# Three PE transposes per step replaced by DMA transposes, and the step reordered, in a delay-attention and LoRA kernel

## The chip, the cores and the metric

The kernel runs on one core of one Trainium2 chip. The metric is the device time of one execution in microseconds. One execution was recorded by the hardware profiler.

## What is computed

The reference makes a state-space kernel `h` of 64 channels by 128 rows by 1024 positions (`_L0_tok_ref`), and then works on each channel (a tile of 128 rows by 1024) in two residual stages. Cut to what matters:

```
f = rfft(xh);  corr = irfft(f * conj(f), n=L)          # xh = layernorm(h), each row of 1024
weights, delay = top_k(corr, 6)
delays_agg = sum(roll of xh by each delay * softmax(weights))
h = h + delays_agg
...
base  = x @ W_org.T                                    # x = layernorm(h)
coeffs = softmax(keys . (Wq mean(x)) / sqrt(128))      # 8 experts, per channel
delta = sum_e coeffs_e * (x @ lora_down_e) @ lora_up_e # rank 64 each
h = h + base + delta
```

Shapes: rows of L = 1024, 64 x 128 of them; `W_org` 1024x1024, `lora_down` 8x1024x64, `lora_up` 8x64x1024.

## The kernel before

`tables` and `generate` build the constants and write `h` to DRAM (`k_rows`). `tower`, from L590, does the rest, and the change is in it alone. It works channel by channel through a software pipeline: in step i, five channels are in work at once. In the code `has(r, u, 3)` marks work for channel i+3, and so on. Sixty of the steps run in a hardware loop (`steps`, L684), two per turn. The order on each engine is the order of the code of its `step` function, written by hand, and engines meet by counting semaphores (`upto`).

- Channel i+3: SP has loaded the row tile `kt`. VectorE takes statistics (L957), POOL makes 1/sigma (L796), ACT normalizes to `xn` (L859). VectorE (L1027 to L1034) and POOL (L802, L814, L815) fold `xn` by its symmetry into `fo`, four parts of 256. SP writes `kt` twice in a row to DRAM (`k_twice`, L752), so that a delayed row is one contiguous read.
- Channel i+2: TensorE turns `fo` by eight 128x128 transposes into PSUM `tr` (L1138). ACT copies it to f16 as the high part `foT[:, 0]` (L838), and VectorE subtracts to get the low part (L978). Each product is made of three f16 products (`PASSES`), high by high, high by low and low by high. `forward` (L1103) is a cosine and sine transform, 24 products of 256 columns. ACT squares it (`sq`, L868), POOL adds the squares (`pw`, L808), and four transposes (L1161), ACT (L876) and VectorE (L930) make `pT`. `backward` (L1111) gives the correlation. ACT copies half of it (`osb`, L890), VectorE forms `cb` (L1039), and takes the largest values and their places (L1042 to L1067). The event `vals_ready` follows.
- Channel i+1: POOL adds the row base to the delays and issues five indirect DMAs (L787, L790), each of which gathers 128 delayed rows. ACT makes the softmax weights' exponentials (L829) and the starting value of `x2` (L851) from `kb`, a copy of the row tile that SP loads (L744). VectorE adds the five gathered tiles, each with its weight (L1009), takes statistics, ACT normalizes to `x2n` (L886). Eight transposes (L1182), ACT (L896) and VectorE (L1049) make `xT`.
- Channel i: `down_product` (L1079) is 24 products of 512 columns. VectorE sums `xT` over rows (L942), weights it by the keys (`sc`, L949), TensorE averages over the rows (`mean`, L1141), VectorE and ACT make a softmax of it, and VectorE scales the LoRA row: `hs` (L991). Four transposes (L1158), ACT (L872) and VectorE (L926) make `hT`. `base` (L1086, 48 products of 512 columns) and `lora_up` (L1094, 24) add into PSUM `acc`.
- Channel i-1: VectorE adds `acc` to `x2` (L938), and SP stores it (L739).

`low_parts` (L923) stands between the fourth and the fifth gathered sum. PSUM `tr` is shared by all four kinds of transpose. In the first three steps the weights are split into high and low parts in between (L863, L880, L833 on ACT, L983, L1001, L1022 on VectorE).

## Time and profile before

| | |
|---|---|
| median of 3 runs | 2172.6 us (2168.28 to 2173.11) |
| the profiled execution's own time | 2169.25 us |
| its span, first to last instruction | 2167.4 us |
| mean granted TensorE clock | 0.978 |
| busy: TensorE (PE) | 1928.2 us, 89% |
| busy: VectorE (DVE) | 1853.5 us, 86% |
| busy: POOL, ACT | 828.6 us and 796.6 us |
| moved by DMA | 394.80 MB, mean 182 GB/s |

Times are microseconds unless marked ns. PE is TensorE's matrix product, PEld its weight load, DVE VectorE, ACT ScalarE, POOL GpSimd, SP the engine that issues the plain DMAs. The product loop of the tower begins at 340.9 us of the span with the first `down_product`, and the last one begins at 2141.5; before it the constants and `h` are made. A busy share is an average over stages; what bounds a stage is read from the waits in it. Busy times of products are modelled at their ends, and overlap a little.

### The profile page before, as it was taken

What the parts mean: (1) busy time and instruction counts of PE and PEld (TensorE: products, weight loads), DVE (VectorE), ACT (ScalarE), POOL (GpSimd) and SP (SyncE); (2) the same over time, 40 slices, a digit from 0 to 9 for tenths busy, and PEclk for the clock granted to TensorE, in tenths of its full rate; (3) what the DMA queues carried; (4) which work ended last, traced back from release to release, by engine and by line L of the source; (5) the groups of instructions that cost most, each with busy time, mean ns of one, the idle gap of its engine ahead of it and who ended that gap; (6) DMA issues with size and microseconds to landing.
All of it is one profiled execution on the core that took longest, in us unless ns stands there. A gap on an engine that the chain in (4) does not pass through costs nothing.

```text
span 2167.4 us, 32865 instructions
## 1 busy us (share of the span) xinstructions
PE 1928.2 (89%) x10644; PEld 1115.5 (51%) x10644; DVE 1853.5 (86%) x3587; ACT 796.6 (37%) x1435; POOL 828.6 (38%) x913
## 2 busy tenths in 40 slices
PE   0467537999999999999999999999999999999998
PEld 0455423555555555555555555555555555555553
DVE  8999758888888888888888888888888888888874
ACT  6699832332333323333233332233323333233321
POOL 3000042444444444444444444444444444444431
PEclk9999858999999999999999999999999999999999
DMA  5277764555555545555555545555555555555542
GB/s 217 86 217 230 208 237 165 185 190 188 174 194 192 173 177 177 181 194 191 187 174 194 188 168 181 180 183 194 184 185 183 194 186 170 180 180 185 184 156 78
DMA packets 120071, 394.80 MB, mean 182 GB/s; under 512 B 12272, under 2 KB 12656, under 8 KB 119920
## 3 DMA queue, kind: packets, MB, share of 16 engines
q1 hardware_dynamic: 73968, 226.73, 29.3%
q0 software_dynamic: 46080, 167.79, 24.2%
q8 instruction: 11, 0.18, 0.0%
q14 instruction: 12, 0.10, 0.0%
HBM read 260.25 MB, written 134.22 MB: 182 GB/s over the span
## 4 chain that ended last, share of the span: by engine, by line
PE 31%; DVE 28%; DVEq 11%; issue 6%; POOL 5%; ACT 4%; DMA 2%; POOLq 0%; ACTq 0%
DVE x L1009 11%; PE acc L1086 11%; PE hps L1079 7%; PE acc L1094 4%; PE fe L1103 4%; PE tr L1117 3%; POOL pw L808 3%; DVEq L1011 2%; DVE st L914 2%; DVE x L938 2%; DVEq L916 2%; DMA gb<-k_twice,idx 2%; DVEq L1052 2%; DVE foT L978 2%; PE fe L1111 2%
## 5 line engine op out<-in xcount | busy, mean ns | idle before, releaser
L1086 PE MATMUL acc<-w,xT 128*128 128x512 f16 x3072 | 693.8, 379 | 0.0
L1009 DVE SCALAR_TENSOR_TENSOR x<-gb,wfac,x 128x1024 f32<-128x1024 f32 x320 | 521.3, 1629 | 27.8 <-DMA gb<-k_twice,idx 14.0
L1086 PEld LDWEIGHTS acc<-w,xT 128*128 128x128 f16 x3072 | 301.0, 99 | 320.0
L790 POOL DMA_INDIRECT gb<-k_twice,idx x320 | 307.8, 962 | 154.2 <-issue 154.2
L1094 PE MATMUL acc<-u,hT 128*128 128x512 f16 x1536 | 352.2, 379 | 1.9 <-DVE u L1022 1.0
L1079 PE MATMUL hps<-d,xT 128*128 128x512 f16 x1536 | 344.7, 381 | 9.9 <-DVE xT L1049 9.9
L1079 PEld LDWEIGHTS hps<-d,xT 128*128 128x128 f16 x1536 | 145.7, 98 | 204.0 <-DVE xT L1049 33.5
L1094 PEld LDWEIGHTS acc<-u,hT 128*128 128x128 f16 x1536 | 149.9, 98 | 156.6 <-DVE hT L926 1.4
L886 ACT ACTIVATE x2n<-x,n 128x1024 f32<-128x1024 f32 x64 | 79.4, 1240 | 382.2 <-POOL n L820 382.2
L582 PE MATMUL ps_k<-wav,wp 128*128 128x256 f32 x512 | 130.6, 419 | 77.9 <-DVE wp L566 77.9
L1103 PE MATMUL fe<-fwd,foT 128*128 128x256 f16 x1536 | 181.5, 276 | 10.4 <-DVE foT L978 9.7
L787 POOL TENSOR_TENSOR idx<-lag,rowbase 128x5 uint32<-128x5 uint32 x64 | 12.3, 193 | 448.3 <-DVEq L1067 448.3
L1103 PEld LDWEIGHTS fe<-fwd,foT 128*128 128x128 f16 x1536 | 149.3, 99 | 50.6 <-issue 14.6
L838 ACT ACTIVATE foT<-tr 128x1024 f16<-128x1024 f32 x64 | 65.5, 1023 | 271.2 <-PE tr L1117 271.2
L582 PEld LDWEIGHTS ps_k<-wav,wp 128*128 128x128 f32 x512 | 107.2, 212 | 101.0 <-ACT kst L522 54.0
L808 POOL TENSOR_TENSOR pw<-sq 128x512 f32<-128x512 f32 x64 | 113.3, 1771 | 78.9 <-ACT sq L868 78.9
L802 POOL TENSOR_TENSOR odd<-xn 128x511 f32<-128x511 f32 x64 | 98.9, 1545 | 99.4 <-ACT xn L859 99.4
L818 POOL TENSOR_TENSOR n<-c,mhalf 128x1 f32<-128x1 f32 x64 | 35.2, 550 | 250.3 <-DVEq L921 250.3
L531 ACT ACTIVATE pr<-wb,s2b 128x64 f32<-128x64 f32 x512 | 123.8, 335 | 14.8 <-DVE s2b L548 14.8
L814 POOL TENSOR_TENSOR fo<-odd 128x256 f32<-128x256 f32 x64 | 107.3, 1677 | 0.1
L938 DVE SCALAR_TENSOR_TENSOR x<-acc,scale,x 128x1024 f32<-128x1024 f32 x64 | 82.1, 1284 | 27.9 <-issue 16.2
L1111 PE MATMUL fe<-inv,pT 128*128 128x258 f16 x768 | 97.8, 277 | 8.5 <-DVE pT L930 8.5
(186 smaller groups left out, 2609.0 us busy)
## 6 DMA issues: line engine op xcount, KB each, us to landing
k_twice<-kt SPq DMA_DIRECT2D x128, 512.0 KB, 3.5
k_rows<-kst SPq DMA_DIRECT2D x64, 512.0 KB, 6.4
kt<-k_rows SPq DMA_DIRECT2D x64, 512.0 KB, 3.2
kb<-k_rows SPq DMA_DIRECT2D x64, 512.0 KB, 6.4
out<-x SPq DMA_DIRECT2D x64, 512.0 KB, 3.3
gb<-k_twice,idx POOLq DMA_INDIRECT x320, 7.2
wa<-in_w_re SPq DMA_DIRECT2D x16, 256.0 KB, 2.8
wb<-in_w_im SPq DMA_DIRECT2D x16, 256.0 KB, 3.0
```

Of the source, the lines that this page charges most:

```text
L531: last = nc.scalar.activation(pr[:, u, j, k], wb[:, u, j], ACT.Copy, scale=s2b[:, u, j, k:k + 1])
L582: last = nc.tensor.matmul(ps[:, j, q * PART:(q + 1) * PART], wp[:, u, j, 2 * q:2 * q + 2].rearrange("p a c -> p (a c)"), wav[:, u, j], sta ...
L790: G.indirect_dma_start(gb[:, s], None, twice[(u + 1) % 2], bass.IndirectOffsetOnAxis(ap=idx[:, s:s + 1], axis=0)).then_inc(gathered[s], 16)
L808: G.tensor_tensor(pw[:, :], sq[:, 0], sq[:, 1], ALU.add).then_inc(S["p_ready"], 1)
L814: G.tensor_tensor(fo[:, a, 2], lo, hi, ALU.subtract).then_inc(S["fold_odd"], 1)
L938: stt(x2[:, t], acc[:, :, :].rearrange("p a b -> p (a b)"), scale[:, 3:4], x2[:, t], ALU.mult, ALU.add).then_inc(S["out_ready"], 1)
L1009: last = stt(x2[:, t], gb[:, s], wf[:, t, s:s + 1], x2[:, t], ALU.mult, ALU.add)
L1079: m = mm(hps[:, :], x[:, a, c], d16[:, b, c], start=first, stop=last)
L1086: m = mm(acc[:, o], x[:, a, c], w16[:, b, c, o * 512:(o + 1) * 512], start=c == 0 and (a, b) == (0, 0), stop=False, skip_group_check=True)
L1094: m = mm(acc[:, o], hT[:, a, c], u16[:, b, c, o * 512:(o + 1) * 512], start=False, stop=c == RC - 1 and a == 1, skip_group_check=True)
L1103: m = mm(fe[:, part // 2, (part % 2) * Q:(part % 2 + 1) * Q], foT[:, a, 2 * part + c], fwd[:, b, 2 * part + c], start=c == 0 and (a, b) == ...
L1111: m = mm(fe[:, part, 0:MS], pT[:, a, 2 * part + c], inv[:, b, 2 * part + c], start=c == 0 and (a, b) == (0, 0), stop=c == 1 and a == 1)
```

## The change

All of it is in `tower`.

- `fo`, `pw` and `hs` are no longer transposed by TensorE. Each is first halved in SBUF: ACT copies it to f16 (`fh[:, 0]`, `ph[:, 0]`, `hh[:, 0]`) and VectorE subtracts that from it to get the low part. Then one DMA with transposition, issued by SP, turns both halves into `foT`, `pT` and `hT`: 128 x 2048 f16 for the fold, 128 x 1024 for each of the others.
- TensorE's step now is: `forward`, `down_product`, half of `base`, `backward`, the other half of `base`, the transposes of `x2n`, all of `lora_up`, and `mean` for the next channel.
- The fold of channel i+3 is halved and turned at the end of its own step. The index, the gathers, the exponentials, the weights and the starting sum of channel i+2 also move to the end of that step, and the five gathered sums of VectorE follow in the next one. They add into a tile of their own, `part_sum`, and the last one writes `x2`. `kb` is loaded a step earlier.
- `xsum` and `sc` are made at the end of the step, right behind the low part of `xT`, and VectorE's next step begins with the maximum of `mean`. `nk`, a copy of two numbers, goes.
- The low parts of the weights are made one step earlier in the first steps.

SP's order in a step becomes: load `kt`, store `out`, turn power, write `k_twice` twice, turn LoRA row, turn fold, load `kb`.

The diff, cut to its core (moved lines that stay as they are have been left out):

```diff
@@ SP @@
                 if has(r, u, 2):
-                    if has(r, u, 1):
-                        sp.wait_ge(S["acc0_done"], gone_need)
-                    sp.dma_start(kb[:, :], k_rows[bass.ds(row2, H), :]).then_inc(base_loaded[t2], 16)
+                    sp.wait_ge(S["p_lo"], p_need)
+                    sp.sem_inc(source_ready, 1)
+                    sp.dma_start(pT[:, :, :, :].rearrange("p a c h -> p (a c) h"),
+                                 ph[:, :, :].rearrange("p a f -> p (a f)"), transpose=True).then_inc(S["p_turned"], 16)
...
                         sp.dma_start(copies[t3][copy], kt[:, t3]).then_inc(doubled[t3], 16)
+                if has(r, u, 0):
+                    sp.wait_ge(S["h_lo"], h_need)
+                    sp.sem_inc(source_ready, 1)
+                    sp.dma_start(hT[:, :, :, :].rearrange("p a c h -> p (a c) h"),
+                                 hh[:, :, :].rearrange("p a f -> p (a f)"), transpose=True).then_inc(S["h_turned"], 16)
+                if has(r, u, 3):
+                    sp.wait_ge(S["fold_lo"], fold_need)
+                    sp.sem_inc(source_ready, 1)
+                    sp.dma_start(foT[:, :, :, :].rearrange("p a c h -> p (a c) h"),
+                                 fh[:, :, :].rearrange("p a f -> p (a f)"), transpose=True).then_inc(S["fold_turned"], 16)
+                if has(r, u, 3):
+                    if has(r, u, 2):
+                        sp.wait_ge(S["acc0_done"], init_need)
+                    sp.dma_start(kb[:, :], k_rows[bass.ds(row3, H), :]).then_inc(base_loaded[t3], 16)
@@ POOL: order now n1, pw, odd, fo, n2, and then @@
+                if has(r, u, 2):
...
+                    dma_upto(pool, doubled, r, u, 2, 32)
+                    upto(pool, "x2_ready", r, u, 1)
+                    upto(pool, "vals_ready", r, u, 2)
+                    G.tensor_tensor(idx[:, :], lag[:, :], rowbase[:, :].broadcast_to([P, GATHERS]), ALU.add)
+                    pool.drain()
+                    for s in range(GATHERS):
+                        G.indirect_dma_start(gb[:, s], None, twice[u % 2],
+                                             bass.IndirectOffsetOnAxis(ap=idx[:, s:s + 1], axis=0)).then_inc(gathered[s], 16)
@@ ACT: order now ex8, sq, xn, ph, hh, x2n, osb, fh, e6, xT, part_sum @@
-                    A(foT[:, 0].rearrange("p c h -> p (c h)"), tr[:, :, :].rearrange("p a b -> p (a b)"), ACT.Copy)\
-                        .then_inc(S["foT_hi"], 1)
-                    A(hT[:, 0].rearrange("p c h -> p (c h)"), tr[:, 1], ACT.Copy).then_inc(S["hT_hi"], 1)
-                    A(pT[:, 0].rearrange("p c h -> p (c h)"), tr[:, 0], ACT.Copy).then_inc(S["pT_hi"], 1)
+                    upto(act, "p_turned", r, u, 1, 16)
+                    upto(act, "p_ready", r, u, 2)
+                    A(ph[:, 0], pw[:, :], ACT.Copy).then_inc(S["p_hi"], 1)
+                    upto(act, "h_turned", r, u, -1, 16)
+                    upto(act, "hs_ready", r, u, 0)
+                    A(hh[:, 0], hs[:, :], ACT.Copy).then_inc(S["h_hi"], 1)
+                    upto(act, "fold_turned", r, u, 2, 16)
+                    upto(act, "fold_odd", r, u, 3, 2)
+                    upto(act, "even_folded", r, u, 3)
+                    A(fh[:, 0], fo[:, a].rearrange("p a b -> p (a b)"), ACT.Copy).then_inc(S["fold_hi"], 1)
...
+                if has(r, u, 2):
+                    t = u % 2
+                    upto(act, "x2_ready", r, u, 1)
+                    upto(act, "wf_ready", r, u, 2)
+                    dma_upto(act, base_loaded, r, u, 2)
+                    A(part_sum[:, :], kb[:, :], ACT.Identity, scale=wf[:, t, 6:7], bias=wf[:, t, 7:8])\
+                        .then_inc(S["acc0_done"], 1)
@@ VectorE, the step as it now begins @@
+                if has(r, u, 0):
+                    upto(dve, "mean_done", r, u, 0)
+                    V.tensor_reduce(soft[:, 0:1], mean[:, :], axis=AX, op=ALU.max)
+                    dve.drain()
+                    ts(soft[:, 1:2], soft[:, 0:1], -SCORE).then_inc(S["smax_done"], 1)
                 if has(r, u, -1):
                     upto(dve, "acc_done", r, u, -1)
...
                     stats(kt[:, a], st, mv, c1[:, a], "stats1")
                 if has(r, u, 0):
                     upto(dve, "sexp_done", r, u, 0)
                     V.reciprocal(soft[:, 3:4], soft[:, 2:3])
+                if has(r, u, 1):
+                    upto(dve, "acc0_done", r, u, 1)
+                    gather_sum(r, u, (0, 1))
+                if has(r, u, 2):
+                    upto(dve, "p_hi", r, u, 2)
+                    V.tensor_tensor(ph[:, 1], pw[:, :], ph[:, 0], ALU.subtract).then_inc(S["p_lo"], 1)
+                if has(r, u, 1):
+                    gather_sum(r, u, (2,))
+                if has(r, u, 0):
+                    dve.drain()
+                    upto(dve, "h_hi", r, u, -1)
                     upto(dve, "down_done", r, u, 0)
                     stt(hs[:, :].rearrange("p (e r) -> p e r", e=E), hps[:, :].rearrange("p (e r) -> p e r", e=E),
...
+                    gather_sum(r, u, (3,))
+                if has(r, u, 0):
+                    dve.drain()
+                    upto(dve, "h_hi", r, u, 0)
+                    V.tensor_tensor(hh[:, 1], hs[:, :], hh[:, 0], ALU.subtract).then_inc(S["h_lo"], 1)
+                if has(r, u, 1):
+                    gather_sum(r, u, (4,))
@@ VectorE, behind evn, even_folded, cb, max_index and the small ones up to vals_ready @@
+                if has(r, u, 3):
+                    a = (u + 3) % 2
+                    upto(dve, "fold_hi", r, u, 3)
+                    V.tensor_tensor(fh[:, 1], fo[:, a].rearrange("p a b -> p (a b)"), fh[:, 0], ALU.subtract)\
+                        .then_inc(S["fold_lo"], 1)
...
+                    upto(dve, "mean_done", r, u, 0)
+                    V.tensor_reduce(sc[:, :], xkq[:, :, :], axis=AX, op=ALU.add).then_inc(S["sc_ready"], 1)
@@ TensorE @@
+                if has(r, u, 2):
+                    upto(pe, "corr_done", r, u, 1)
+                    upto(pe, "fold_turned", r, u, 2, 16)
+                    forward().then_inc(S["f_done"], 1)
...
                 if has(r, u, 2):
-                    transposes(tr_flat, fo[:, a].rearrange("p a b -> p (a b)"), 8).then_inc(S["t1_done"], 1)
...
-                    transposes(tr[:, 1], hs[:, :], RC).then_inc(S["h_tr"], 1)
-                    transposes(tr[:, 0], pw[:, :], 4).then_inc(S["t2_done"], 1)
+                    upto(pe, "sq_done", r, u, 2)
+                    upto(pe, "p_turned", r, u, 2, 16)
+                    backward().then_inc(S["i_done"], 1)
...
+                    upto(pe, "h_turned", r, u, 0, 16)
+                    for c in range(RC):
...
+                        m = lora_up([c])
+                    m.then_inc(S["acc_done"], 1)
                 if has(r, u, 1):
+                    upto(pe, "smax_done", r, u, 0)
+                    upto(pe, "sexp_done", r, u, 0)
+                    upto(pe, "sc_ready", r, u, 1)
+                    mm(mean[:, :], mean_of[:, :], sc[:, :], start=True, stop=True).then_inc(S["mean_done"], 1)
```

## Rows read from the trace of the kernel before

**Rows 1.** Windows of the span: busy time by engine, TensorE clock, DMA share, GB/s.

```profile
core 0: us, PE busy (x) PEld busy (x) DVE busy (x) ACT busy (x) POOL busy (x), PEclk, DMA share, GB/s
820.00:1663.00 843.00, 821.36 (x4660) 459.60 (x4658) 737.39 (x1569) 258.16 (x383) 370.05 (x412) 1.00 0.53 182
...
1007.00:1011.00 4.00, 4.00 (x25) 2.41 (x24) 3.27 (x14) 1.02 (x1) 3.08 (x4) 1.00 0.85 263
...
1019.00:1023.00 4.00, 3.57 (x20) 1.82 (x19) 3.92 (x4) 1.19 (x2) 2.93 (x3) 1.00 0.01 2
```

**Rows 2.** Waits of VectorE and TensorE, 820 to 1663: total us, times, longest.

```profile
DVE cb L1039 <- ACT osb L890: 20.1, 30, 0.7
...
PE tr L1117 <- ACT x2n L886: 12.2, 15, 0.8
...
DVE x L938 <- issue: 8.3, 15, 0.6
...
PE tr L1117 <- POOL pw L808: 6.6, 15, 0.5
DVE evn L1027 <- issue: 5.7, 30, 0.2
DVE soft L973 <- issue: 2.6, 14, 0.2
DVE rsum L962 <- issue: 2.6, 14, 0.2
PE hps L1079 <- DVE xT L1049: 2.4, 15, 0.2
```

**Rows 3.** One step in the timeline: start, duration, engine, line, instruction, count.

```profile
1004.61 0.21 DVE L1066 SCALAR_TENSOR_TENSOR val<-own,m,keep 128x2 f32<-128x2 f32 x1
...
1006.40 0.34 SPq L739 DMA_DIRECT2D out<-x  x1
1006.41 1.04 POOL L790 DMA_INDIRECT gb<-k_twice,idx  x1 [1.20 <-issue]
...
1007.79 0.22 DVE L949 TENSOR_REDUCE sc<-xkq 128x8 f32<-128x64 f32 x1
1007.93 0.16 DVE L952 COPY nk<-n 128x2 f32<-128x2 f32 x1
1008.23 0.69 DVE L914 BATCH_NORM_STATS2 st<-kt 128x6 f32<-128x512 f32 x1
...
1008.50 1.04 PE L1117 MATMUL tr<-ident,fo 128*128 128x128 f32 x8
...
1009.26 0.30 PEld L1141 LDWEIGHTS mean<-sc,mean_of 128*128 128x128 f32 x2
1009.37 0.29 PE L1141 MATMUL mean<-sc,mean_of 128*128 128x8 f32 x2
...
1013.39 2.78 PE L1103 MATMUL fe<-fwd,foT 128*128 128x256 f16 x24
1013.62 7.04 DVE L1009 SCALAR_TENSOR_TENSOR x<-gb,wfac,x 128x1024 f32<-128x1024 f32 x4
...
1016.28 1.02 ACT L868 ACTIVATE sq<-fe 128x1024 f32<-128x1024 f32 x1 [1.70 <-PE fe L1103]
...
1020.74 0.69 DVE L926 TENSOR_TENSOR hT<-tr,hT 128x512 f16<-128x512 f32 x1
...
1021.94 1.27 DVE L1009 SCALAR_TENSOR_TENSOR x<-gb,wfac,x 128x1024 f32<-128x1024 f32 x1
```

**Rows 4.** Groups by line, 820 to 1663: busy us, mean ns, idle before.

```profile
L808 POOL TENSOR_TENSOR pw<-sq 128x512 f32<-128x512 f32 x29 | 51.4, 1772 | 33.0 <-ACT sq L868 33.0
...
L872 ACT ACTIVATE hT<-tr 128x512 f16<-128x512 f32 x29 | 17.3, 597 | 58.1 <-PE tr L1117 58.1
```

**Rows 5.** Issue to landing, 820 to 1663, of `out` (L739), `kb` (L744), `gb` (L790).

```profile
DMA to landing us min/median/max: 3.3/3.3/3.4
DMA to landing us min/median/max: 5.6/6.5/7.0
DMA to landing us min/median/max: 5.5/7.1/9.2
```

More of the change, by code:

```diff
@@ L724, in step @@
             def step(r, u):
-                t4, t3, t2, tm = ((u + o) % 2 for o in (4, 3, 2, -1))
-                row4, row2, rowm = (number(r, 2 * H, (u + o) * H) for o in (4, 2, -1))
+                t4, t3, tm = ((u + o) % 2 for o in (4, 3, -1))
+                row4, row3, rowm = (number(r, 2 * H, (u + o) * H) for o in (4, 3, -1))
                 xn_need = number(r, 2, u + 3)
@@ L730, in step @@
                 gone_need = number(r, 2, u + 2)
+                init_need = number(r, 2, u + 3)
+                p_need, h_need, fold_need = (number(r, 2, u + o + 1) for o in (2, 0, 3))
                 if has(r, u, 4):
@@ L778, in step @@
             def step(r, u):
-                if has(r, u, 1):
-                    if at(r, u, -1):
-                        pool.wait_ge(down_lo, 1)
-                    dma_upto(pool, doubled, r, u, 1, 32)
-                    upto(pool, "x2_ready", r, u, 0)
-                    upto(pool, "vals_ready", r, u, 1)
-                    G.tensor_tensor(idx[:, :], lag[:, :], rowbase[:, :].broadcast_to([P, GATHERS]), ALU.add)
-                    pool.drain()
-                    for s in range(GATHERS):
-                        G.indirect_dma_start(gb[:, s], None, twice[(u + 1) % 2],
-                                             bass.IndirectOffsetOnAxis(ap=idx[:, s:s + 1], axis=0)).then_inc(gathered[s], 16)
+                a = (u + 3) % 2
                 if has(r, u, 3):
-                    a = (u + 3) % 2
                     upto(pool, "stats1", r, u, 3)
@@ L994, in step @@
                 if has(r, u, 1):
-                    t = (u + 1) % 2
-                    upto(dve, "acc0_done", r, u, 1)
-                    for s in range(GATHERS):
-                        if s == LOW_PARTS_AT and at(r, u, -1):
-                            dve.wait_ge(w_hi, 1)
-                            stt(w16[:, 1, WH:IC], half[:, :, :], scale[:, 0:1], w16[:, 0, WH:IC],
-                                ALU.mult, ALU.subtract).then_inc(w_lo, 1)
-                        if s == LOW_PARTS_AT:
-                            low_parts(r, u)
-                        if isinstance(r, int):
-                            dve.wait_ge(gathered[s], 16 * (2 * r + u + 2))
-                        else:
-                            dve.wait_ge(gathered[s], r * 32 + 16 * (u + 2))
-                        last = stt(x2[:, t], gb[:, s], wf[:, t, s:s + 1], x2[:, t], ALU.mult, ALU.add)
-                        if s < GATHERS - 1:
-                            dve.drain()
-                    last.then_inc(S["x2_ready"], 1)
-                if not has(r, u, 1):
-                    low_parts(r, u)
+                    gather_sum(r, u, (3,))
[3 more added lines that the diff above has]
+                    V.tensor_tensor(hh[:, 1], hs[:, :], hh[:, 0], ALU.subtract).then_inc(S["h_lo"], 1)
                 if has(r, u, 1):
+                    gather_sum(r, u, (4,))
                     dve.drain()
                     stats(x2[:, (u + 1) % 2], st2, mv2, c2, "stats2")
-                if at(r, u, 0):
-                    dve.wait_ge(up_hi, 1)
-                    for c in range(RC):
-                        stt(u16[:, 1, c], half[:, c], scale[:, 2:3], u16[:, 0, c], ALU.mult, ALU.subtract)\
-                            .then_inc(up_lo, 1)
                 if has(r, u, 3):
@@ new lines, in step @@
+                if has(r, u, 2):
+                    t = u % 2
+                    upto(dve, "wexp_done", r, u, 2)
+                    V.reciprocal(rsum[:, 0:1], wsum[:, :])
+                    dve.drain()
+                    V.tensor_tensor(rsum[:, 1:2], rsum[:, 0:1], n1[:, t, 0:1], ALU.mult)
+                    dve.drain()
+                    ts(wf[:, t, 0:6], e6[:, :], rsum[:, 1:2])
+                    ts(wf[:, t, 6:7], e6[:, 5:6], rsum[:, 1:2], 1.0, ALU.mult, ALU.add)
+                    V.tensor_copy(wf[:, t, 7:8], n1[:, t, 1:2])
+                    dve.drain().then_inc(S["wf_ready"], 1)
```

215 lines of the change are left out of this document (82 added, 133 removed).

## The prediction

> **What bounds the kernel now.** I read the windows first, then the waits, then one step in the timeline, then the landing times of the DMAs. The stretch from 820 to 1663 us holds 30 steps of the tower, so a step takes 843.00 / 30 = 28.10 us. TensorE is busy for 821.36 us of it (97%) at full clock, VectorE for 737.39 us (87%) [rows 1]. That looks like a kernel bound by TensorE with VectorE well behind, and the change takes work from TensorE. The waits say otherwise. VectorE waits 20.1 us for `osb`, 8.3 before L938, 5.7 before L1027 and 2.6 + 2.6 before two short ones: 39.3 us, or 1.31 a step. Its busy time of 24.58 leaves 3.52 us a step, so some 2.2 us are its drains and issue gaps. VectorE's own program is about 26.8 us long when nothing holds it. TensorE waits 12.2 + 6.6 + 2.4 = 21.2 us, 0.71 a step, so its program is 27.4 us [rows 2]. The two are 0.6 us apart, and whoever relieves one meets the other.
>
> **TensorE after the change.** The eight transposes of `fo` take 1009.37 - 1008.50 = 0.87 us from start to start [rows 3]; at the same rate the four of `hs` and four of `pw` take another 0.87. Removed: 1.74 us. What is left is 28.10 - 0.71 - 1.74 = 25.65 us. If TensorE were the only bound, 63 steps times 2.45 us would be saved. It is not.
>
> **VectorE after the change.** Its instructions are nearly the same in number and shape. The three low-part subtractions (L978, L926, L930) stay, of 1024, 512 and 512 elements; they read SBUF twice where they read PSUM once. The sum, against 28.10 us:
> - The copy `nk` and its drain go: 1008.23 - 1007.93 = -0.30 [rows 3].
> - The wait before L938 (8.3 / 30 = 0.28) and that before the maximum of `mean` (2.6 / 30 = 0.09) are replaced by one at the step's start: -0.37 [rows 2].
> - That one is new. `sc` is now made by the last VectorE instruction of a step, and the first one of the next step waits for `mean` of it. Nothing stands between them on VectorE. Now the instruction behind `sc` starts 0.14 us after it. After the change the path is `sc` 0.22, semaphore 0.07, weights and product of `mean` 0.40 (load at 1009.26, 0.11 before the product at 1009.37, which takes 0.29), semaphore 0.11: 0.80 [rows 3]. +0.66.
> - Two more drains, before `hs` and before the low part of `hh`: +0.10, from the gaps of 0.05 to 0.1 us that a drain leaves in the timeline.
> - A gathered sum (L1009) took 1.27 us at 1021.94, when POOL was done, and four beside POOL's tensor operations took 7.04, or 1.76 each. The one at L926, which reads PSUM, took its 0.69 at 1020.74 with POOL still at `fo` [rows 3]. The new low parts of `ph` and `hh` read SBUF twice in or near POOL's busy stretch, and all four POOL operations now lie beside gathered sums. I take +0.25; the bounds are -0.2 (POOL lies beside `hs` more) and +0.6.
> - The wait of 0.67 us for `osb` stays: statistics, POOL, `x2n`, `osb` and `cb` follow one another as now.
>
> 28.10 - 0.30 - 0.37 + 0.66 + 0.10 + 0.25 = **28.4 us a step**, VectorE's round. TensorE then idles 2.8 us in it.
>
> **The transposing DMAs.** No row shows one. They move 512 KB for the fold and 256 KB each for power and LoRA row, SBUF to SBUF. What matters is where each falls.
>
> *Fold.* Its low part ends; SP issues the DMA; it lands; TensorE runs the forward transform 2.78; `sq` 1.02; `pw` 1.77; `ph` about 0.60 (as L872); then VectorE's low part of `ph`. With semaphores that is X + 6.8, X from issue to landing [rows 3, 4]. VectorE reaches the same low part by its own work in: weights 1.0, low part of `xT` 1.3, `xsum` to `sc` 1.8, the `mean` round 0.66, maximum 0.3, output sum 1.2, statistics 2.0 and 0.1, two gathered sums 3.5: 11.8 us (start to start in the same step; the ends of these pieces are in [rows 3]). So X up to 5.0 us costs nothing; each us beyond it costs one per step. For X the rows give: `out`, 512 KB, issued at the very moment of the first gather as the fold will be, 3.3 us; `kb`, issued in the middle of the gathers, 5.6 to 7.0, median 6.5; gathers 5.5 to 9.2 [rows 5]. I take 3.3 to 4.5, by `out`, since the place is the same and SP has nothing else in flight. Below 3.3 nothing is gained, as `mean` holds TensorE until the step's end anyway. "Advanced Engine Details and Errata" of the Trainium skill (X-Bar Transpose) says that transposing DMAs on TRN2 are as fast as regular ones; by that X is the 3.3 of `out` and the sum stays.
>
> *Power.* Issued about 7.8 us into VectorE's round; the backward transform stands 2.6 + 5.2 + 5.2 = 13.0 us behind the forward one, about 12.6 in the round. It has 4.8 us against the 3.3 of `out` for twice the bytes, and TensorE has 2.8 us to spare. 0.
>
> *LoRA row.* On SP it stands behind both copies of `kt`, which wait for `x2_ready` at about 14.1, not at its own 12.7. A transfer of 512 KB (0.52 MB) is 1.7 us of all 16 engines, as they moved 263 GB/s at a share of 0.85 [rows 1]. Issued at 15.0 behind two such, and 2.8 more for itself, it lands near 21.2; TensorE wants it at 20.1. It waits 1.1 of its 2.8 us. 0.
>
> *Gathers.* They now start after the index in the same step. From the first issue to the first sum there are 7.9 us (9.5 from `vals_ready`, less 1.6 for index and drain) against 7.2 now [rows 3]. Landing takes 7.1 in the median, 9.2 at most [rows 5]. But the fold, `kb` and the next `kt` now join `out` beside them. The DMA engines are 0.85 busy in the first 4 us of that stretch and empty by 1019 [rows 1], so 1.7 us more work each for the fold and `kt` lengthens the burst of 12 us to about 15, mostly behind the first gather. Taken as 0, bounded by 9.2 - 7.9 = +1.3.
>
> The other moved DMAs cost SP 0.34 us each and SP waits most of the step. On ACT three copies from PSUM become three from SBUF, 2.4 us of some 9 in 28: nothing. POOL's gathers end 1.7 us into the next round, before the statistics at 3.5 want it. TensorE's clock is 1.00 through the 30 steps, with waits of up to 0.8 us; what a gap of 1 to 2.8 us does to it, these rows don't show, and I take 0, with nothing below.
>
> **The sum.** 63 steps x (28.4 - 28.1) = +19 us. Ahead of the first step the chain is serial, and there the new DMAs are not hidden: a DMA of about 3.3 takes the place of transposes of about 1 to 2, for the fold and for the power: some +2 each, an estimate from the landing time of `out` and the steady transposes, +4 together. In all +23 on the profiled execution's 2169.25 us, which is 3.35 under the median; on the median of 2172.6 it is 2196.
>
> **The rivals.**
> - *VectorE's round gets shorter* (faster). Without the contention, with the other short wait gone too (0.09) and 0.40 for `mean`: 28.10 - 0.30 - 0.46 + 0.40 = 27.74, a little less if POOL falls on other work: 63 x -0.36 + 4 = -19, 2154. For it: half of VectorE's waits come from TensorE, which is now relieved. Against: `osb` and the new `mean` round remain. It decides where the additions stay under 0.7 us.
> - *The gathers land late.* With 9.2 us, a step is 28.4 + 1.3: +101 + 4, 2278; with 8.2, 2215. For: the burst is longer. Against: 0.7 us more room.
> - *The fold lands like `kb`.* X = 6.5: 28.4 + 1.5, 2290; X = 5.6, 2234.
> - *A transposing DMA is served piece by piece* and takes more than any transfer here. At the slowest gather, X = 9.2: 28.4 + 4.2, about 2460. No row speaks for it. "VectorE: DVE Perf Modes" of the Trainium skill (The three transpose paths) gives 1309 ns for a 128x128 block by DMA; if 16 of them ran in turn, the fold alone would take an estimated 20.9 us and a step over 44.
> - *The sums cancel*: within 0.2% (4 us, about what a measurement of this kernel can tell from no change), 28.0 to 28.1 a step.
>
> **How the numbers follow.** My forecast, a round of 28.2 to 28.8: 0.36. Shorter round: 0.31. Cancel: 0.10. Gathers late 0.11, fold like `kb` 0.09, piece by piece 0.03. Slower is 0.36 + 0.11 + 0.09 + 0.03 = 0.59. The likeliest case alone runs 2183 to 2221. The range has to reach into both sides: down to 27.5 us a step, 2172.6 - 38 + 4 = 2139; up to the upper part of the late cases, 29.6 a step, 2271.
>
> **What would show it.** Right: TensorE's busy share falls below 93%, VectorE shows a wait of 0.5 to 0.7 us for `mean` in every step, the `osb` wait is still 0.67, the fold's DMA lands within 5.0 us and the forward transform waits for `mean`, not for the DMA. Wrong: VectorE waits at the low part of `ph` (the fold is late), at the first gathered sum (gathers), TensorE's clock under 1.00, or steps under 28.0 us with VectorE over 92% busy.

## The result, and the profile after

The changed kernel takes 2294.86 us (median of 4 runs, 2293.95 to 2299.15) beside 2172.12 for the kernel before on the same chip: ratio 1.0572 [1.0553, 1.0591], 123 us more. The prediction said 23 us more and a range up to 2271. The profiled execution took 2293.98 us, of which the span is 2292.2, with a mean TensorE clock of 0.93 (before 0.98).

First, where in the span the time lies. TensorE loads weights for `down_product` once a channel, so its first and last load mark the tower's ends.

The line of the down product, before:
```profile
L1079 PEld LDWEIGHTS hps<-d,xT x1536: 95/98/147, 340.9 to 2146.2; 128*128 128x128 f16 x192
```
and after:
```profile
L1106 PEld LDWEIGHTS hps<-d,xT x1536: 95/98/182, 371.9 to 2271.1; 128*128 128x128 f16 x192
```

From first to last it is 1805.3 us before and 1899.2 after. Less the 4.9 us that the last product itself takes, over 63 steps, a step is **28.58 us before and 30.07 after**, +1.49 each, +94 in all. Another **31.0 us** lie ahead of the first product, and behind the last one the two are alike (21.2 and 21.1). 94 + 31 is the whole difference between the two profiled executions. The ends pull these means: before, the first step takes 33.4 us, and after, the last two, with fewer channels in work, take 24.2 and 22.9. From down product to down product inside the stretch of 820 to 1663 us a step is **28.55 us before and 30.29 after**, +1.74. It also shows an error in my reading: the stretch holds 29.5 steps, not 30 (the per-step numbers of the prediction are 2% small, the base is 28.55 and not 28.10).

The waits of the kernel after, same stretch as [rows 2] (total us, times, longest):
```profile
PEld mean L1188 <- issue: 80.4, 28, 3.4
...
PE mean L1188 <- DVE sc L1094: 67.4, 28, 2.9
DVE part_sum L958 <- DMA gb<-k_twice,idx: 54.9, 52, 3.1
...
DVE cb L1029 <- ACT osb L892: 18.7, 28, 0.7
DVE soft L969 <- PE mean L1188: 15.9, 28, 0.8
...
DVE hs L997 <- issue: 5.5, 28, 0.2
DVE evn L1013 <- issue: 5.3, 28, 0.2
...
PE fe L1130 <- DMA foT<-fh: 4.5, 14, 1.4
...
DVE ph L990 <- ACT ph L873: 2.2, 1, 2.2
```
VectorE now waits 54.9 us for gathered rows, 1.97 a step (the stretch holds 27.8 steps). The new wait for `mean` is there (15.9, 0.57 a step), the one for `osb` has stayed (0.67). The fold's DMA holds TensorE up by 0.16 us a step only.

The page's DMA issues of the kernel after (the last number is the median us from issue to landing), to be read against [rows 5]:
```profile
kt<-k_rows SPq DMA_DIRECT2D x64, 512.0 KB, 8.3
kb<-k_rows SPq DMA_DIRECT2D x64, 512.0 KB, 6.7
out<-x SPq DMA_DIRECT2D x64, 512.0 KB, 8.1
gb<-k_twice,idx POOLq DMA_INDIRECT x320, 10.0
...
foT<-fh SPq DMA_TRANSPOSE x64, 4.3
pT<-ph SPq DMA_TRANSPOSE x64, 3.1
```
The fold is in time, but the gathers went from 7.1 to 10.0 (12.6 at most in the stretch) and `out` from 3.3 to 8.1. The page says of what kind the new traffic is. Before:
```profile
DMA packets 120071, 394.80 MB, mean 182 GB/s; under 512 B 12272, under 2 KB 12656, under 8 KB 119920
```
and after, with the chain that ended last:
```profile
DMA packets 388359, 461.92 MB, mean 202 GB/s; under 512 B 280560, under 2 KB 280944, under 8 KB 388208
...
## 4 chain that ended last, share of the span: by engine, by line
DMA 25%; DVE 24%; DVEq 20%; issue 9%; POOLq 3%; POOL 3%; PE 2%; ACT 2%; ACTq 0%; SPq 0%
```
17% more bytes, but over three times the packets: the three turns move 1 MB a channel in packets under 512 B. Nearly all of the chain's DMA part is gathers.

One step of the kernel after, its end and the beginning of the next (start, us, engine, line, operation, idle before):
```profile
1028.20 1.23 DVE L1060 TENSOR_TENSOR fh<-fo,fh 128x1024 f16<-128x1024 f32 x1
1028.29 1.20 POOL L841 TENSOR_TENSOR idx<-lag,rowbase 128x5 uint32<-128x5 uint32 x1 [5.75 <-DVEq L1051]
...
1029.53 1.84 SPq L773 DMA_TRANSPOSE foT<-fh  x1
...
1030.68 1.04 POOL L844 DMA_INDIRECT gb<-k_twice,idx  x1 [1.20 <-issue]
...
1031.60 0.91 SPq L779 DMA_DIRECT2D kb<-k_rows  x1
...
1033.17 0.35 SPq L745 DMA_DIRECT2D kt<-k_rows  x1
...
1033.49 0.36 PE L1188 MATMUL mean<-sc,mean_of 128*128 128x8 f32 x2 [2.86 <-DVE sc L1094]
...
1034.08 4.31 PE L1130 MATMUL fe<-fwd,foT 128*128 128x256 f16 x24 [0.22 <-DMA foT<-fh]
...
1035.66 0.36 SPq L748 DMA_DIRECT2D out<-x  x1
...
1038.49 1.28 DVE L958 SCALAR_TENSOR_TENSOR part_sum<-gb,wfac,part_sum 128x1024 f32<-128x1024 f32 x1 [0.96 <-DMA gb<-k_twice,idx]
```
Fold, `kb`, `kt`, `out` and five gathers are all issued within 6.2 us. VectorE was free for the first sum at 1037.53, where its wait of 0.96 us begins, 6.9 us behind the first gather's issue. And TensorE, after 2.86 us of idle ahead of `mean`, makes the forward transform in 4.31 us, which took 2.8 before. Of the 28 transforms of the stretch 21 are as slow. The windows of the same moment (us, busy time of PE, PEld, DVE, ACT, POOL, then clock, DMA share, GB/s):
```profile
1028.00:1030.00 2.00, 2.00 (x11) 0.88 (x9) 1.73 (x6) 1.30 (x3) 1.20 (x1) 1.00 0.00 0
1030.00:1034.00 4.00, 0.99 (x5) 0.40 (x3) 3.17 (x8) 1.24 (x1) 2.71 (x3) 0.98 0.84 147
1034.00:1036.00 2.00, 1.92 (x10) 1.37 (x11) 1.93 (x5) 0.36 (x2) 1.39 (x3) 0.50 0.94 276
1036.00:1038.00 2.00, 2.00 (x14) 1.56 (x13) 1.26 (x6) 0.00 (x0) 1.29 (x2) 0.69 0.97 373
```
The granted clock falls to 0.50, the 1.2 GHz level, behind the gap, and is back at 1.00 some 3 us later. The DMA engines are 0.84 busy at 147 GB/s in the 4 us in which the turn runs; the same share carried 263 GB/s in [rows 1].

### The profile page after: what moved, and what is told of

Read it like the earlier page. It is cut to its first block, busy times and chain, and to the rows that moved or that the text cites. A ratio compares the mean times of both kernels' runs of the same rounds, so it can differ in the third digit from the quotient of the medians.

```text
span 2292.2 us, 31253 instructions
## 1 busy us (share of the span) xinstructions
PE 1905.3 (83%) x9620; PEld 1054.2 (46%) x9620; DVE 1836.8 (80%) x3523; ACT 797.8 (35%) x1435; POOL 888.5 (39%) x913
## 4 chain that ended last, share of the span: by engine, by line
DMA 25%; DVE 24%; DVEq 20%; issue 9%; POOLq 3%; POOL 3%; PE 2%; ACT 2%; ACTq 0%; SPq 0%
DMA gb<-k_twice,idx 24%; DVEq L959 8%; DVE part_sum L958 5%; DVEq L1008 5%; DVE ph L990 3%; POOLq L842 3%; POOL gb L844 3%; DVE hs L997 2%; DVE m L1032 2%; DVE st L941 2%; DVE evn L1013 2%; DVEq L1036 2%; DVEq L943 2%; DVE cb L1029 1%; DVE fo L1019 1%
## 5 line engine op out<-in xcount | busy, mean ns | idle before, releaser
L1113 PE MATMUL acc<-w,xT 128*128 128x512 f16 x3072 | 683.6, 379 | 0.0
L958 DVE SCALAR_TENSOR_TENSOR part_sum<-gb,wfac,part_sum 128x1024 f32<-128x1024 f32 x256 | 397.2, 1552 | 128.9 <-DMA gb<-k_twice,idx 128.1
L1130 PE MATMUL fe<-fwd,foT 128*128 128x256 f16 x1536 | 262.0, 349 | 63.9 <-DMA foT<-fh 62.8
L1130 PEld LDWEIGHTS fe<-fwd,foT 128*128 128x128 f16 x1536 | 185.7, 124 | 124.5 <-issue 53.7
L841 POOL TENSOR_TENSOR idx<-lag,rowbase 128x5 uint32<-128x5 uint32 x64 | 78.8, 1231 | 371.5 <-DVEq L1051 371.5
L1188 PE MATMUL mean<-sc,mean_of 128*128 128x8 f32 x128 | 25.9, 274 | 161.3 <-DVE sc L1094 161.3
L878 ACT ACTIVATE hh<-hs 128x512 f16<-128x512 f32 x64 | 40.3, 630 | 341.4 <-DVE hs L997 341.4
L861 ACT ACTIVATE sq<-fe 128x1024 f32<-128x1024 f32 x64 | 65.5, 1024 | 240.0 <-PE fe L1130 240.0
L817 POOL TENSOR_TENSOR pw<-sq 128x512 f32<-128x512 f32 x64 | 86.6, 1354 | 70.2 <-ACT sq L861 69.8
L821 POOL TENSOR_TENSOR odd<-xn 128x511 f32<-128x511 f32 x64 | 111.3, 1739 | 2.5 <-ACT xn L868 1.4
```

Source lines behind the costliest of these rows:

```text
L821: G.tensor_tensor(odd[:, 1:HALF], xn[:, 1:HALF], xn[:, L - 1:HALF:-1], ALU.subtract)\
L958: stt(part_sum[:, :], gb[:, s], wf[:, t, s:s + 1], part_sum[:, :], ALU.mult, ALU.add)
L1113: m = mm(acc[:, o], x[:, a, c], w16[:, b, c, o * 512:(o + 1) * 512], start=c == 0 and (a, b) == (0, 0), stop=False, skip_group_check=True)
L1130: m = mm(fe[:, part // 2, (part % 2) * Q:(part % 2 + 1) * Q], foT[:, a, 2 * part + c], fwd[:, b, 2 * part + c], start=c == 0 and (a, b) == ...
```

## The experiments

Each ran beside the kernel before on the same chip, whose median lay between 2170.7 and 2172.2. "Step" is the mean over all 63 and "inside" that of the stretch, both worked out as above.

| kernel | time, us | ratio | first down product, us | step, us | inside, us |
|---|---|---|---|---|---|
| before | 2172.12 | 1 | 340.9 | 28.58 | 28.55 |
| after | 2294.86 | 1.0572 [1.0553, 1.0591] | 371.9 | 30.07 | 30.29 |
| a_loads_late | 2242.94 | 1.0338 [1.0321, 1.0355] | 372.2 | 29.24 | 29.41 |
| b_index_on_dve | 2561.46 | 1.1811 [1.1776, 1.1845] | 373.1 | 34.34 | 34.68 |
| c_both | 2532.6 | 1.169 [1.1648, 1.1731] | 375.2 | 33.8 | 34.12 |
| d_fold_plain | 2243.17 | 1.0334 [1.0317, 1.0352] | 368.1 | 29.34 | 29.53 |
| e_fold_early | 2271.99 | 1.0467 [1.045, 1.0485] | 376.7 | 29.7 | 29.95 |
| f_early_loads_late | 2253.86 | 1.0388 [1.037, 1.0406] | 372.1 | 29.4 | 29.63 |
| g_mean_filled | 2233.01 | 1.0287 [1.027, 1.0304] | 373.7 | 29.1 | 29.33 |
| h_before_plus_turn | 2402.23 | 1.1066 [1.1027, 1.1105] | 339.2 | 32.28 | 32.32 |
| i_before_plus_copy | 2176.19 | 1.0022 [1.0013, 1.0032] | 340.0 | 28.69 | 28.62 |
| j_loads_late_pe_filled | 2229.16 | 1.0267 [1.0249, 1.0285] | 372.3 | 29.1 | 29.24 |
| k_forward_ahead | 2219.01 | 1.0222 [1.0205, 1.0239] | 368.0 | 28.94 | 29.14 |
| l_xT_ahead | 2216.11 | 1.0209 [1.0192, 1.0226] | 366.2 | 28.93 | 29.09 |
| m_prologue | 2289.71 | 1.0545 [1.0527, 1.0562] | 363.6 | 30.02 | 30.23 |
| n_ahead_prologue | 2216.67 | 1.0208 [1.0191, 1.0225] | 365.3 | 28.95 | 29.14 |
| o_ahead_all_plain | 2215.59 | 1.0203 [1.0186, 1.022] | 364.3 | 28.92 | 29.13 |
| p_after_all_plain | 2240.8 | 1.0319 [1.0301, 1.0336] | 365.7 | 29.31 | 29.54 |

### What makes the gathers late: a, b, c, d

**a.** SP's loads of `kt` and `kb` are put back behind the LoRA row's turn and ahead of the fold's.
```diff
 sp: (turn pT, write k_twice twice, turn hT)
+    wait acc0_done; dma kb(i+2)
+    wait xn_ready, doubled; dma kt(i+4)
     dma foT (turn)
-    dma kb(i+3); next step begins with dma kt
```


> SP loads the next kt and kb behind the LoRA row's transposing DMA, when the DMA engines are idle, instead of beside the gathers. Theory 1 (the gathers land late because kb and kt were moved into their burst): landing of gb falls from a median of 10.0 us to 8.5 or less, VectorE's wait for gathers from 2.0 us a step to under 0.7, the step from 30.07 us to about 28.8, in all about -80 us against the changed kernel, 2215. Rival (the fold's transposing DMA, with its small packets, makes them late): landing stays at 9.3 or more and the time falls by under 30 us.

Measured: gathers land in 8.0 instead of 10.0, and `kb` and `kt` in about 4.2. The gathers' wait fell from 1.97 to 0.31 us a step, the time by 52 us, less than the 80 expected. A new wait took part of it back:
```profile
DVE ph L989 <- ACT ph L872: 24.9, 13, 2.3
...
DVE part_sum L957 <- DMA gb<-k_twice,idx: 8.8, 17, 1.0
```
VectorE, no longer held by gathers, reaches the low part of `ph` before the power is there, 0.87 us a step in the mean: 1.9 us in each of 13 steps, none in the others. 18 of the 28 forward transforms run at the lower clock, for 4.2 to 4.5 us.

**b.** The index is added on VectorE; POOL goes straight to the gathers. **c** is a and b together.
```diff
 pool:   upto(pool, "vals_ready", r, u, 2)
-        G.tensor_tensor(idx, lag, rowbase, add); pool.drain()
+        pool.sem_inc(gathers_go, 1)
 dve:    (lag, val)
+        dve.drain(); V.tensor_tensor(idx, lag, rowbase, add)
         dve.drain().then_inc(S["vals_ready"], 1)
```


> VectorE adds the row base to the delays, so POOL goes straight to the gathers. In the changed kernel POOL's index takes 1.20 us, since VectorE's low part of the fold holds it up, and the gathers follow 1.20 us behind. Theory 1 (the loop from vals_ready over the gathers to vals_ready sets the step): the first gather is issued about 2 us earlier, the landing time stays at 10, and the step falls by 1.2 to 1.9 us (to VectorE's own 28.4), 75 to 120 us in all. Rival (the DMA engines are simply full until the same moment): landing grows by what the issue gains, and the time moves by under 20 us.

> Both edits. No wait for gathers is left; the step is VectorE's own, 28.4 us by the prediction's sum. Ahead of the first step the 31 us lost there fall by some 6. Expected 2172 + 31 - 6 - 10 = 2187 us. Rival (another wait, for a transposing DMA, comes next): VectorE waits at the low part of ph or TensorE at forward by more than 0.5 us a step, and the time stays over 2215.

Both expectations missed, b by some 350 us. Its timeline shows what turned round:
```profile
1020.87 1.34 POOL L844 DMA_INDIRECT gb<-k_twice,idx  x1 [6.76 <-DVEq L1053]
...
1021.39 2.09 SPq L774 DMA_TRANSPOSE foT<-fh  x1
...
1022.51 0.94 POOL L844 DMA_INDIRECT gb<-k_twice,idx  x1 [0.31 <-issue]
...
1031.46 4.21 PE L1132 MATMUL fe<-fwd,foT 128*128 128x256 f16 x24 [5.74 <-DMA foT<-fh]
```
The first gather is issued 0.52 us before the fold instead of 1.15 after. The fold then lands in 9.9 us (median; 4.3 in the kernel after) and the gathers in 11.7. TensorE waits 138.3 us for the fold in 25 steps and VectorE 118.0 for `ph`. In the kernel after, POOL's index took 1.20 us where 0.19 is what it takes alone, beside VectorE's low part of the fold, and this chance makes 1.0 us of the fold's head start of 1.15. c has the loads out of the way and the same order, and there the fold lands in 9.4 us and the gathers in 9.9. I had meant to remove a cost and removed the protection.

**d.** The fold is moved by a plain copy, so the transform is of unturned data. Same bytes.
```diff
-sp.dma_start(foT ... "p a c h -> p (a c) h", fh ..., transpose=True)
+sp.dma_start(foT ... "p a c h -> p (a c h)", fh ...)
```


> The fold's DMA is a plain copy of the same bytes; the turn itself is left out. Theory 1 (bytes and places matter): it lands within 4 us as before, the gathers still land late, 9.5 or more, and the time falls by under 25 us. Rival (the transposing form is what hurts): landing of gb under 8.7 us and the time falls by 60 us or more.

It lands in 2.9 us instead of 4.3, the gathers in 9.2 (median), and the time falls by 52 us, as much as in a. Neither of the two expectations came true: for the one the time falls too much, for the other the gathers improve too little. So neither the form of the packets nor the moved loads is the whole cause. Each fills the burst. One reservation: in d the delays come from unturned data, so the rows gathered may be others; h and i below are free of that.

### The turn's price, by itself: h, i

To the kernel before, with its order as it is, one DMA of 512 KB is added in each step right behind the store of `out`, of data that nobody reads; in h a turn, in i a plain copy.
```diff
 sp.dma_start(out_rows ..., x2[:, tm])
+sp.wait_ge(extra_done, ...)
+sp.dma_start(dt_ ..., ds ..., transpose=True).then_inc(extra_done, 16)   # i: without transpose
```


> The kernel before, with one more transposing DMA of 128 x 2048 f16 per step, of data that nobody reads, issued by SP right behind the store of out, that is beside the gathers. Theory 2: coming behind the first gather, it lands in 9 us or more, and it makes the gathers late, median 8.5 or more where the room is 7.2 us, so that the step grows by 0.8 us or more, 50 us or more in all. Rival (the transposing DMA costs no more than its bytes): it lands in 5 to 7 us, the gathers in 8 or less, and the time grows by under 30 us.

> The same with a plain copy of the same bytes. Theory 2: it lands in 5 to 7 us and the gathers in 7.5 to 8; the time grows by 10 to 40 us, clearly less than with the transposing form. Rival: no difference between the two forms.

The copy costs 5 us in the whole kernel (under the 10 to 40 expected), the turn 231. VectorE's wait and the packets in h,
```profile
DVE x L1019 <- DMA gb<-k_twice,idx: 143.1, 71, 5.4
```
```profile
DMA packets 253191, 428.36 MB, mean 178 GB/s; under 512 B 145392, under 2 KB 145776, under 8 KB 253040
```
and in i:
```profile
DVE x L1019 <- DMA gb<-k_twice,idx: 8.2, 24, 0.9
```
```profile
DMA packets 129287, 428.36 MB, mean 197 GB/s; under 512 B 13296, under 2 KB 13680, under 8 KB 129136
```
Equal bytes at an equal place: 132 thousand more packets under 512 B, some 2100 a turn, and the turn lands in 15.4 us beside the gathers where the copy lands in 6.6, with the gathers at 12.7 against 8.1. The turn's issue also holds SP for 6.9 us (median) and with it the load of `kb`; but `kb`'s only reader, the starting value of `x2` on ACT, shows no wait in h, so the cost does not come that way. This is the sharpest pair of the study.

### The fold out of the gathers' way, and the clock: e, f, g, j

**e.** VectorE's low part of the fold, and with it the turn, goes to before the maximum of `cb`; the fold is then issued 4.5 us ahead of the first gather (1021.83 and 1026.33). **f** is e and a together.
```diff
 dve:    cb; dve.drain().then_inc(S["corr_done"], 1)
+        V.tensor_tensor(fh[:, 1], fo, fh[:, 0], subtract).then_inc(S["fold_lo"], 1)
         V.max(m8, cb) ...
-        (the same, behind vals_ready)
```


> VectorE makes the fold's low part right behind cb instead of behind vals_ready, so SP issues the fold's transposing DMA about 3 us ahead of the first gather, and POOL's index is free of it; kb and kt stay beside the gathers. Theory 2, formed on the four runs before (the fold's transposing DMA and the gathers take the DMA engines from each other, and who comes first wins): the fold lands in 4.3 us or less, the gathers in 8.5 to 9.3, TensorE never waits for the fold, and the time falls to about 2230. Rival (only kb and kt matter beside the gathers): landing stays at 10 and the time at 2280 or more.

> The early fold together with kt and kb loaded behind the LoRA row's DMA. Theory 2: gathers land in 7 to 7.6 us as in the kernel before, no wait for them or for the low part of ph is left, the step is VectorE's own, 28.4 to 28.7 us, and the time is 2172 + 31 = about 2200. Rival (TensorE's halved clock in the forward transform holds the low part of ph): VectorE still waits 0.5 us or more a step there, and the time is 2215 or more.

e: 23 us gained, where I had expected 65; the gathers' wait is 0.64 a step, but VectorE now waits for `ph` (22.6 us in the stretch), for the weights' exponentials (13.6) and for the fold's high part (5.2). f: no wait for gathers at all, and yet 11 us slower than a and 54 over what I expected: `ph` is late by 1.27 us a step, and the waits for the exponentials (13.6) and the fold's high part (5.2) are there too. The forward transform runs at the lower clock in two steps of three (mostly 4.45 us), and TensorE idles 68.3 us ahead of `mean`.

**g** is f with VectorE's output sum and statistics moved ahead of the maximum of `mean`, and ACT's `sq` ahead of `ex8`. **j** is a with eight products of 512 columns that nobody reads, ahead of `mean`, to fill TensorE's gap.
```diff
 pe (j): upto(pe, "sc_ready", ...) and mean
+        upto(pe, "hs_ready", r, u, 0)
+        for k in range(8): mm(hps, x[:, 0, k], d16[:, 0, k], start=True, stop=True)
```


> On top of the kernel before this one in the list, VectorE starts its step with the output sum and the statistics and takes the maximum of mean behind them. Theory (VectorE's round sets the step and the wait for mean is part of it): the wait of 0.54 us a step goes, and the time falls by about 35 us, to 2165. Rival (another loop of the same length stands behind it): the time falls by less than 12 us.

> The kernel with kt and kb late, in which TensorE also makes 8 products of 512 columns that nobody reads ahead of mean, in time that it else idles. Theory 3 (the idle time of 2 to 3 us at the step's end lowers TensorE's clock, the forward transform then takes 4.4 instead of 2.8 us, and the low part of ph comes late by that): the forward transform takes 2.8 us in every step, VectorE's wait for ph falls from 0.86 us a step to under 0.2, and the time falls by 25 to 55 us from 2243. Rival (the clock is off the path): the time stays within 10 us.

g: the `mean` wait is gone, 21 us instead of the 35 expected; `ph` still waits 32.7 us. j: the forward group's mean falls from 333 to 284 ns, 2.79 us in every step of the stretch but one, granted clock 1.00 in it:
```profile
L1129 PE MATMUL fe<-fwd,foT 128*128 128x256 f16 x1536 | 191.1, 284 | 67.3 <-DMA foT<-fh 65.9
```
beside a:
```profile
L1129 PE MATMUL fe<-fwd,foT 128*128 128x256 f16 x1536 | 244.1, 333 | 65.2 <-DMA foT<-fh 63.6
```
The wait for `ph` falls from 24.9 to 4.0 us, and the time by 14 us, about half of the least that I had expected (25). So doing more work is faster here, and these 14 us are what the full clock gives back, less what the extra products cost.

### The step without its new waits: k, l

**k** is g, and TensorE makes the next channel's forward transform ahead of `mean` instead of behind it. **l** is k with the low part of `xT` between the values and the weights on VectorE, to cover the exponentials.
```diff
+    if has(r, u, 3): upto corr_done, fold_turned(u+3); forward().then_inc(S["f_done"], 1)
     if has(r, u, 1): ... mm(mean ...)
-    if has(r, u, 2): upto corr_done, fold_turned(u+2); forward()   # start of the step
```


> On top of the kernel with the early fold, the late loads and the filled mean wait, TensorE makes the next channel's forward transform ahead of mean, in the gap where it idles. Theory 3: the transform then runs at full clock or early enough not to matter, VectorE's wait of 1.1 us a step for ph goes, the step is 28.0 us and the time about 2165 from 2233. Rival (mean comes late behind the transform, or another loop follows at once): VectorE waits for mean instead and the time stays over 2205.

> On top of that, the low part of xT stands between vals_ready and the weights, where VectorE waits 0.49 us for ACT's exponentials, and the low part of the base weights is made behind the weights instead of ahead of the index in the first steps. Expected -31 us in the steps and -4 ahead of them: about 2130, under the kernel before. Rival (VectorE's round no longer sets the step): less than 12 us off.

All VectorE's waits of k in the 843 us:
```profile
DVE cb L1028 <- ACT osb L891: 19.4, 29, 0.7
DVE rsum L1066 <- ACT e L906: 14.1, 29, 0.5
DVE evn L1012 <- issue: 5.5, 29, 0.2
DVE fh L1034 <- ACT fh L902: 5.4, 29, 0.2
DVE x L969 <- issue: 3.8, 15, 0.3
DVE soft L978 <- issue: 2.8, 15, 0.2
DVE part_sum L957 <- DMA gb<-k_twice,idx: 0.3, 1, 0.3
```
But for one wait of 0.3 us, gathers are gone from the list, and so are `mean` and `ph`; the clock is 1.00, and the step is still 0.36 us over before in the mean (28.94) and 0.59 inside the stretch (29.14). I had expected 68 us from it, and it gave 14. l removed the `rsum` wait but `ph` waited again (28.1 us): 3 us, where I had expected 35.

### What was still open: m, n, o, p

**m** and **n** take the one-off halving of the weights out of the prologue's path, in the kernel after and in k. In **o** and **p** all three turns are plain copies, in k and in the kernel after (transform, lags and LoRA product are of unturned data).
```diff
 act/dve, step -3: (fh high, fh low)
+        d16 high / d16 low      # stood ahead of them
 dve, step -2:     (weights of the channel, xT ...)
+        w16 low                 # stood right behind vals_ready
```


> The kernel after, with the one-off work of the prologue put off the path: both halves of the down matrix behind the fold's halving, the low part of w behind the second channel's weights. Theory (the 31 us ahead of the first down product are partly this work, put in front of the fold's turn and of the index): first forward 4 us earlier, index 0.2 instead of 4.5 us, first down product at 360 to 365 instead of 372, the step unchanged at 30.1, time 2294 - 8 to 2294 - 12. Rival (the prologue is a chain of turns, gathers and half-clock forwards and the one-off work has slack somewhere else): first down product still at 370 or later, time within 3 us.

> The same edit on k_forward_ahead. Theory: first down product at 358 to 363 instead of 368, step still 28.94, time 2219 - 6 to 2219 - 10, still 37 to 42 us over the kernel before. Rival: no change, within 3 us.

> k_forward_ahead with all three turns made plain copies of the same bytes (the transform, the lags and the LoRA product are then of unturned data). Theory A (what is left in the step of k, 28.94 against 28.58, is VectorE's own round: its wait for the weights' exponential, contended low parts, drains): step 28.7 to 29.0, first down product 3 to 5 us earlier, time 2219 - 3 to 2219 - 18. Theory B (the transposing form still costs the step something that the waits don't show): step 28.4 or under, time under 2185.

> The kernel after with all three turns made plain copies. The single fold as a plain copy gave 2243. Theory (the other two turns lie where nothing waits): step 29.2 to 29.4, first down product 3 to 5 us earlier, time 2235 to 2243. Rival (power's and the LoRA row's packets also hold the gathers): step under 29.0, time under 2225.

In the kernel after, POOL's index ahead of the first gathers lies beside the low part of w:
```profile
318.79 4.48 DVE L1055 SCALAR_TENSOR_TENSOR w<-half,scale,w 128x4096 f16<-128x4096 f32 x1
318.87 4.46 POOL L841 TENSOR_TENSOR idx<-lag,rowbase 128x5 uint32<-128x5 uint32 x1 [8.97 <-DVEq L1051]
```
m: this index takes 0.19 instead of 4.46 us and the first down product comes 8.3 us earlier at an unchanged step; the median fell by 5.2, a little less than expected. n: 2.7 us earlier, short of what I expected. o: step 28.92 against 28.94, inside 29.13 against 29.14: with the gaps and waits mended, the transposing form costs the steady step nothing that can be measured, and theory A holds. p is within 2.4 us of d, its step 29.31 against 29.34: the turns of power and LoRA row show no share in the lateness. Ahead of the first down product p is 6.2 us earlier than the kernel after, d 3.8: that much of the prologue's loss goes with the transposing form.

## Why the prediction was wrong

VectorE's step inside the stretch, from the windows and waits (us; busy / waits / the rest, that is drains and issue):

| | busy | waits | rest | step |
|---|---|---|---|---|
| before | 24.97 | 1.44 | 2.14 | 28.55 |
| after | 24.61 | 3.68 | 2.00 | 30.29 |
| k | 25.36 | 1.77 | 2.01 | 29.14 |

The waits before are 42.6 us and not the 39.3 of the prediction, which left out two lines:
```profile
DVE st L914 <- issue: 2.1, 14, 0.2
DVE x L1009 <- DMA gb<-k_twice,idx: 1.2, 2, 0.7
```
The step grew by 1.74: 2.24 more of waits, 0.36 less busy, 0.14 less of the rest.

- **"Gathers ... Taken as 0, bounded by +1.3": the step that failed.** It measured +1.97 a step, beyond its bound; 63 of them are 124 us, part of it set off by shorter busy time. Two of its numbers were wrong. The smaller was the room: VectorE was ready 6.9 us behind the first issue, not 7.9, as the index took 1.20 us beside the low part of the fold where I took the 0.19 of before. The larger was the landing time: 10.0 against 7.1. I counted the bytes of the fold, 1.7 us of all engines, put them "mostly behind the first gather", and took the 9.2 of the old burst as an upper end for a new and fuller one. The fold is issued 1.15 us ahead of the first gather, and in the 4 us in which it runs the engines carry 147 GB/s at a share of 0.84. The runs split the lateness: moving the two loads away brings 52 us (a), the plain form of the fold also 52 (d). The rival "gathers land late" (0.11) named the right wait with too small a price, 2278, and put it on a longer burst only.
- **"... as fast as regular ones; by that X is the 3.3 of `out` and the sum stays."** X is 4.3, within the 5.0, and the forward transform waits for `mean`: this step held. The rule that I drew on is of the Trainium skill, "Advanced Engine Details and Errata" (X-Bar Transpose), that transposing DMAs are as fast as regular ones. This case's runs agree only roughly with it where the turn goes first: 4.3 against 2.9 for a copy of the same bytes (d). Beside gathers they disagree, and the measurement decides: 15.4 against 6.6 (h, i), and 231 us against 5. I asked only what the turn suffers (X), never what it does to the others. The Trainium skill's "DMA: Bandwidth & Descriptors" (Queues, rings and completion order) has each engine round-robin between queues packet by packet. Small packets of the turn against large ones of a gather would then get fewer bytes a turn of the round; the 15.4 of h and the reversal in b, 4.3 to 9.9 with the first gather 0.52 us ahead, would fit that. It is an argument and not shown: no view here tells how the engines alternate.
- **"I take 0, with nothing below" for TensorE's clock: failed.** Behind the gap ahead of `mean` that I predicted (2.8; 2.86 in the timeline) the granted clock is 0.50, and the forward transform takes 4.31 us. In the kernel after the late gathers still cover it. Without them it costs 14 us (j against a). My own sum has the direction: cover 11.8 against X + 6.8 is 11.1, but 12.7 with 1.6 us more, 0.9 late. The size it misses: a shows 1.9 us late in 13 steps and nothing in the others, and that this is 0.87 in the mean is luck.
- **`mean` round +0.66: right**, 0.57. **`osb` 0.67: right**, 0.67.
- **`nk` and drains, -0.20 together: right in sign.** `nk` had taken 0.19 of busy time, the rest went from 2.14 to 2.00, and a new wait ahead of `hs` (5.5, 0.20 a step) takes part of it back.
- **Contention +0.25: wrong sign in the kernel after, too small in k.** The five gathered sums take 1.49 us in the mean, (172.8 + 35.8) / 140, against 1.64 before, as the waits spread them, and the low part of `ph` 1.18 for 0.68. In k the low part of `ph` takes 1.56, +0.88 on its 0.68, and busy time is 0.39 over before, though `nk` with its 0.19 is gone: 0.58, close to my upper bound of 0.6.
- **The two waits before `x` and the maximum, -0.37: right**, but k has another in their place, 0.49 for the weights' exponential, which VectorE now follows at once.
- **Prologue +4: mis-sized, 31.** m settles 8 of it: both halves of the down matrix had come ahead of the fold's turn, and w's low part (4.48 us) held POOL's index to 4.46. p (against the kernel after) puts 6 on the transposing form of the turns; whether the two add up no run shows. The rest is not separated by a run; in the timeline of the kernel after two forwards at the lower clock (4.8 and 5.3 us), the up matrix's halving (3.7 and 4.9) ahead of the low part of `xT`, and a forward of 4.85 ahead of the first down product stand in it. Before, the up matrix was halved only behind that product, so part of the 31 is work that moved, not work added.

So VectorE's round was the right thing to add up, and the +23 left out what filled it. k, the version without the burst, takes 48 us more than before (49.6 between the profiled executions: 27 in the prologue and 63 x 0.36 = 23 in steps), and my sum of steps was 19. That closeness is luck in two ways. Inside the stretch k is 0.59 a step over before, twice my 0.30, and the short steps at the end hide part of it. And the largest term of my sum, the wait for `mean`, is not in k, and two that I did not have stand in its place, for the exponentials (0.49) and for the fold's high part (0.19). The failed term is the gathers'. No version turned TensorE's relief into time: in the kernel after and in k VectorE's round, waits included, sets the step, in b and c the way over the late fold and `ph`. None of the versions beat the kernel before; of those that compute what the kernel before does the lowest are n and l, at 1.0208 and 1.0209, which can't be told apart.

## What to carry to other kernels

When a transfer is added beside latency-bound ones, price what it does to them, not only its own landing, and count packets beside bytes: 512 KB cost 5 us as a copy and 231 us as a turn at the same place. Take the longest landing of an old burst for no bound once the burst has grown. And before removing a small delay, look what it orders: a slow index kept the fold ahead of the gathers, and with the order turned, by 1.7 us, the kernel lost 267 us.

## What the runs showed of the hardware

- A transposing DMA of 512 KB holds SP 1.8 us at the issue (median; 6.9 in h, beside the gathers), where a plain one of the same size holds it 0.47 (i).
- A POOL tensor operation of 5 elements took 1.20 us beside a VectorE operation with two SBUF inputs, 4.46 beside one of 4.48 us, and 0.19 in the kernel before, where the VectorE operation beside it (L938) reads one input from PSUM. "Advanced Engine Details and Errata" of the Trainium skill (GPSIMD Details) says that the two share an interface there; the three rows agree.
- TensorE's clock went from the 2.4 to the 1.2 GHz level behind idle times of 2.9 us, and unread products in the gap kept it up (j). The length of the last gap does not tell alone: in a, behind eight gaps of 1.81 to 1.91 us, the transform took 2.79 us four times and 4.3 to 4.46 us four times.
